# A fused attention, expert and convolution kernel: convolution banks read in halves, row moments in pieces, other banks for the experts' outputs and other places for the routing's links

### What is the reference?

```python
def _L1_xattn_ref(k, v, q, ssm_kernel, D, head_dim):   # k = v = context, q = layernorm(x)
    ...
    kv = jnp.einsum('bhil,bhjl->bijhl', k_, v_)
    kv_f = jnp.fft.rfft(kv, n=fft_size)
    kernel_f = jnp.fft.rfft(ssm_kernel, n=fft_size)
    y = jnp.fft.irfft(kv_f * kernel_f, n=fft_size)[..., :L]
    out = y + kv * D[None, None, None, :, None]
    out = jnp.einsum('bijhl,bhil->bjhl', out, q_)
    ...

def _L1_ffn_ref(x, gate_w, expert_bias, shared_w1, shared_w2, routed_w1, routed_w2):
    ...
    capacity = max(1, int(CAPACITY_FACTOR * T / E_r))          # 4096 / 7
    shared_sum = jax.vmap(_ffn, in_axes=(None, 0, 0))(flat_x, shared_w1, shared_w2).sum(0)
    aff = jax.nn.sigmoid(flat_x @ gate_w + expert_bias)
    _, topk_idx = jax.lax.top_k(aff, TOP_K)                    # 2 of 7
    ...
    _, sel_idx = jax.lax.top_k(score, capacity)                # the best tokens of each expert
    ...
    out = jax.vmap(_ffn)(inp, routed_w1, routed_w2)
    routed_sum = jnp.zeros_like(flat_x).at[sel_idx].add(out * w[:, :, None])
    return (shared_sum + routed_sum).reshape(B, S, D)
```

### Which lines change?

- Where a unit is followed by one other turn and then a unit (`halved`), its banks are read in two halves: near terms of two banks, copies of two banks, then the other two. The next unit of the set starts when the first half is copied, and waits for the second before its third bank.
- The row moments of a tile, four in one go behind one unit, are taken two behind each of two units, and their aggregation behind a third. The inverse on GpSimd and the normalisation on ScalarE come one unit later.
- The five output tiles of a routed expert go to banks 6, 7, 2, 3, 6 and no longer 6, 7, 6, 7, 6.
- The links of the routing stand at other places: empty links after some steps, one link inside each block's output products, counts ahead of the block's product on VectorE; the low part of the hidden values stands ahead of or behind the link; the first two slot transposes move up into the last block.
- In the second sublayer, two pieces of the next weights share one load semaphore, and each waits for both loads.

```diff
...
-                stage2_loaded = [signal(f"stage2_loaded{i}") for i in range(len(stages2))]
+                pairs2 = [signal(f"stage2_pair{i}_loaded") for i in range(len(stages2) // 2)]
+                stage2_loaded = [pairs2[i // 2] for i in range(len(stages2))]
...
+                def pair_loaded_by(piece):
+                    return 16 * sum(loads_of(i) for i in range(piece // 2 * 2, piece // 2 * 2 + 2))
...
-                            act.wait_ge(stage2_loaded[b], loaded_by(b, len(stages2)))
+                            act.wait_ge(stage2_loaded[b], pair_loaded_by(b))
...
-                            dve.wait_ge(stage2_loaded[b], loaded_by(b, len(stages2)))
+                            dve.wait_ge(stage2_loaded[b], pair_loaded_by(b))
...
+            halved = [turns[i][1] for i in range(len(turns) - 2)
+                      if turns[i][0] == "unit" and turns[i + 1][0] != "unit" and turns[i + 2][0] == "unit"]
+
+            def halves(n):
+                return [slice(0, KB // 2), slice(KB // 2, KB)] if n in halved else [slice(0, KB)]
...
-                    if old and old[0] == "unit":
+                    split = kind == "unit" and old and old[0] == "unit" and old[1] in halved
+                    if split:
+                        pe.wait_ge(copied_half, halved.index(old[1]) + 1)
+                    elif old and old[0] == "unit":
                         pe.wait_ge(copied, old[1] + 1)
...
                         for o in range(KT):
+                            if split and o == KT // 2:
+                                pe.wait_ge(copied, old[1] + 1)
...
                 def copy_unit(n):
                     y = set_4d(("unit", n))
-                    act.wait_ge(near_done, n + 1)
                     act.wait_ge(crossed, n - 1)
-                    act.run.copy(yx[n % 2][:, :, 12:44], y[:, :, 0:4 * HR])
-                    act.run.copy(yx[n % 2][:, :, 0:12], y[:, :, 20:4 * HR]).then_inc(copied, 1)
+                    for part in halves(n):
+                        whole = part.stop == KB
+                        if whole:
+                            act.wait_ge(near_done, n + 1)
+                        else:
+                            act.wait_ge(near_half, halved.index(n) + 1)
+                        act.run.copy(yx[n % 2][:, part, 12:44], y[:, part, 0:4 * HR])
+                        act.run.copy(yx[n % 2][:, part, 0:12], y[:, part, 20:4 * HR]).then_inc(copied if whole else copied_half, 1)
...
-                        if n >= READY and n % 8 == 5:
+                        if n >= READY and n % 8 == 6:
                             normalise((n - READY) // 8)
...
+                    for part in halves(n):
+                        nk = part.stop - part.start
+                        q = qx[g % 2][:, n % 2, part, :]
+                        f = terms[n % 2][:, part, :, :]
+                        dve.run.tensor_tensor(f[:, :, :, 0:4], y[:, part, 0:4 * HR].rearrange("p n (i d) -> p n i d", d=4),
+                                              window(q, 0, [[16, nk], [1, HR], [1, 4]]), ALU.mult)
+                        far = y[:, part, 4 * HR:NP_]
+                        dve.run.tensor_tensor(window(f, 4, [[HR * HR, nk], [4 * HR, 2], [HR, 4]]),
+                                              far.unsqueeze(2).broadcast_to([P, nk, 2, 4]),
+                                              window(q, 4, [[16, nk], [4, 2], [1, 4]]), ALU.mult
+                                              ).then_inc(near_done if part.stop == KB else near_half, 1)
...
-                def statistics(r):
+                def tile_moments(r, js):
                     dve.wait_ge(tiles_added, r + 1)
-                    dve.wait_ge(row_normalised, r - 1)
-                    for j in range(BLK):
+                    for j in js:
                         ins = dve.run.bn_stats(bn[:, j, :], xl_of[r][:, j, :])
                     dve.settle(ins)
+
+                def statistics(r):
+                    dve.wait_ge(row_normalised, r - 1)
                     for j in range(BLK):
...
-                        if n >= READY and n % 8 == 3:
+                        if n >= READY and n % 8 in (3, 4):
+                            tile_moments((n - READY) // 8, range(n % 8 % 3 * 2, n % 8 % 3 * 2 + 2))
+                        elif n >= READY and n % 8 == 5:
                             statistics((n - READY) // 8)
...
-                        if n >= READY and n % 8 == 4:
+                        if n >= READY and n % 8 == 5:
                             inverse((n - READY) // 8)
...
             links = [([("affinity", 1), ("rank", SEEN // 8)], []), ([("mask",)], [])]
-            links += [([], [])] * 6 + [([], [("score_turn",)])]
+            links += [([], [])] * 6 + [([], [("score_turn",)]), ([], [])]
             links += [([("count", i)], [("total", i)]) for i in range(len(BITS))]
-            links += [([("final",)], [("final_total",)]), ([("choose",)], [("place",)]), ([("number",)], [("slots_turn",)]),
-                      ([("slots",)], [])]
+            links += [([("final",)], [("final_total",)]), ([("choose",)], []), ([], [("place",)]),
+                      ([("number",)], [("slots_turn",)]), ([("slots",)], []), ([], [])]
             for c in range(2 * TOKT // HOT):
                 links.append(([("hot", c)], [("table", c - 1)] if c else []))
+                if c in (2, 5):
+                    links.append(([], []))
             links.append(([], [("table", 2 * TOKT // HOT - 1)]))
             links.append(([("ids",)] + [("gather", e, i) for e in range(2) for i in range(NT)], []))
             links = iter(links)
...
                 for part in range(8):
                     f, half_, piece = part // 4, 1 - part // 2 % 2, part % 2
-                    before_part, after_part = next(links, ([], []))
+                    if part % 4 == 0:
+                        low_made = (blk or part) and before_part and before_part[0][0] != "count"
+                        if low_made:
+                            order.append(("hidden_low", blk, 0) if part else ("hidden_low", blk - 1, 1))
+                    elif part % 4 == 1 and (blk or part > 1) and not low_made and before_part and before_part[0][0] != "count":
+                        order.append(("hidden_low", blk, 0) if part > 1 else ("hidden_low", blk - 1, 1))
+                        low_made = True
                     order += before_part
-                    if part % 4 == 0 and (blk or part):
-                        order.append(("hidden_low", blk, 0) if part else ("hidden_low", blk - 1, 1))
+                    if part % 4 == 1 and (blk or part > 1) and not low_made:
+                        order.append(("hidden_low", blk, 0) if part > 1 else ("hidden_low", blk - 1, 1))
                     order.append(("hidden", blk, f, half_, piece))
                     order += after_part
+                    before_part, after_part = next(links, ([], []))
+                    if part % 4 == 3 and before_part and before_part[0][0] == "count":
+                        order += before_part
+                        before_part = []
+                    if blk == NBLK - 1 and part in (4, 5):
+                        order.append(("slot_turn", 0, part - 4))
                     if part % 4 == 3:
                         order.append(("product", blk, f))
                     if part == 1 and blk:
                         for j in range(BLK):
+                            if j == 2:
+                                order += before_part
                             order.append(("out", blk - 1, j))
+                            if j == 2:
+                                order += after_part
+                                before_part, after_part = next(links, ([], []))
                             if j:
                                 order.append(("out_add", blk - 1, j - 1))
                             order += later[j:j + 1]
@@ -1831,8 +1885,7 @@
...
-            order.append(("hidden_low", NBLK - 1, 1))
-            order += [("slot_turn", 0, i) for i in range(NT)]
+            order += [("slot_turn", 0, 2), ("hidden_low", NBLK - 1, 1), ("slot_turn", 0, 3), ("slot_turn", 0, 4)]
...
                 elif name == "routed":
-                    banks.plan((name, *at), 6 + at[1] % 2)
+                    banks.plan((name, *at), (6, 7, 2, 3, 6)[at[1]])
...
```

More of the change, by code:

```diff
@@ L1356, in build_program @@
             copied = signal("convolved_copied")
+            near_half = signal("near_terms_of_first_half_done")
+            copied_half = signal("first_half_copied")
             near_done = signal("near_terms_done")
@@ L1495, in near_terms @@
                     y = set_4d(("unit", n))
-                    q = qx[g % 2][:, n % 2, :, :]
-                    f = terms[n % 2][:, :, :, :]
                     dve.wait_ge(convolved, n + 1)
@@ L1554, in vector_convolution @@
                         if n >= HT:
+                            tile_moments(n, range(BLK))
```

(1 more changed line is left out.)

### What did one profiled run look like?

How to read it: one execution, slowest core, us unless ns; L and a number is a source line. 1 busy time by engine, 2 the same in 40 slices (tenths; PEclk the granted TensorE clock), 3 DMA queues, 4 the chain that set the end, 5 groups by cost and what they waited for, 6 DMA issues and landing times. The chain is left out here.

```text
span 2044.3 us, 35178 instructions
## 1 busy us (share of the span) xinstructions
PE 1912.9 (94%) x13798; PEld 1629.1 (80%) x13798; DVE 1396.4 (68%) x2817; ACT 802.7 (39%) x1484; POOL 641.8 (31%) x507
## 2 busy tenths in 40 slices
PE   5799999999999999999999996999989989988997
PEld 3588888888888888999999995776777687767886
DVE  7778888888887866555555552788866847784554
ACT  5545555555455533122222212444534443232332
POOL 2433443333333330000000001776755620002553
PEclk6799999999999999999999997999999978998999
DMA  4211211111222133323223214535443443324774
GB/s 153 87 62 64 73 63 63 63 63 74 73 72 81 46 112 99 110 94 104 89 98 104 93 63 157 183 109 168 146 124 113 134 174 117 124 83 145 179 179 61
DMA packets 111752, 214.66 MB, mean 105 GB/s; under 512 B 14243, under 2 KB 34787, under 8 KB 110563
## 3 DMA queue, kind: packets, MB, share of 16 engines
q1 hardware_dynamic: 104194, 195.30, 28.4%
q0 software_dynamic: 7392, 17.11, 4.1%
HBM read 136.11 MB, written 76.34 MB: 104 GB/s over the span
## 5 line engine op out<-in xcount | busy, mean ns | idle before, releaser
L1415 PE MATMUL psum<-kv,toep 128*128 128x288 f32 x1280 | 328.3, 419 | 40.5 <-ACT yx L1463 24.3
L1415 PEld LDWEIGHTS psum<-kv,toep 128*128 128x128 f32 x1280 | 249.3, 196 | 117.0 <-ACT yx L1463 30.4
L168 PE MATMUL psum<-xn_t_h,w_gate_h 128*128 128x256 f32 x768 | 232.9, 303 | 1.3 <-DVE xn_th L293 1.3
L168 PE MATMUL psum<-xn_t_h,w_up_h 128*128 128x256 f32 x768 | 217.6, 283 | 0.0
L169 PE MATMUL psum<-xn_t_l,w_up_h 128*128 128x256 f32 x768 | 217.5, 283 | 0.0
L170 PE MATMUL psum<-xn_t_h,w_gate_l 128*128 128x256 f32 x768 | 217.5, 283 | 0.0
L169 PE MATMUL psum<-xn_t_l,w_gate_h 128*128 128x256 f32 x768 | 217.3, 283 | 0.0
L170 PE MATMUL psum<-xn_t_h,w_up_l 128*128 128x256 f32 x768 | 216.7, 282 | 0.0
L161 POOL TENSOR_TENSOR rstd<-rstd,minus_half 128x2 f32<-128x2 f32 x48 | 35.2, 733 | 520.3 <-DVE rstd L157 520.3
L276 ACT ACTIVATE xn_th<-psum 128x256 f32<-128x256 f32 x192 | 73.8, 384 | 312.1 <-PE psum L170 311.0
L1077 POOL TENSOR_SCALAR_AFFINE_SELECT operands<-operands 128x512 f32<-128x512 f32 x128 | 93.9, 733 | 320.9 <-ACT operands L820 320.9
(11 more groups left out here) (313 smaller groups left out, 4820.0 us busy)
## 6 DMA issues: line engine op xcount, KB each, us to landing
toep<-ssm_padded_scratch SPq DMA_DIRECT2D x64, 256.0 KB, 3.5
kx<-in_ctx_pairs SPq DMA_DIRECT2D x32, 384.0 KB, 4.4
x_scratch<-x_all SPq DMA_DIRECT2D x21, 512.0 KB, 2.8
x_all<-in_x SPq DMA_DIRECT2D x16, 512.0 KB, 3.8
operands<-in_ctx_t SPq DMA_DIRECT2D x16, 512.0 KB, 4.9
xn_t_scratch<-xn_t_h SPq DMA_DIRECT2D x16, 512.0 KB, 2.7
xn_t_scratch<-xn_t_l SPq DMA_DIRECT2D x16, 512.0 KB, 3.6
xn_t_h<-xn_t_scratch SPq DMA_DIRECT2D x16, 512.0 KB, 3.7
```

The source lines that it names most:

```text
L168: pe.run.matmul(out, lhs[0], rhs[0], start=first, stop=False)
L1415: ins = pe.run.matmul(out, w[:, (o - k) * P:(o - k + 1) * P], pairs, start=(k == 0), stop=(k == o))
```

### What were the times without the change?

| | before |
|---|---|
| median of 3 runs | 2039.91 us (2039.51 to 2041.14) |
| profiled execution | 2046.15 us |
| its span | 2044.3 us |
| TensorE matmul busy | 1912.9 us (94%) |
| VectorE busy | 1396.4 us (68%) |
| ScalarE busy | 802.7 us (39%) |
| GpSimd busy | 641.8 us (31%) |
| mean granted TensorE clock | 0.959 |

### Did it help?

The kernel now needs 1.3% less time.

| | before | after |
|---|---|---|
| median of 4 runs each | 2040.38 us (2039.51 to 2041.14) | 2015.23 us (2009.54 to 2016.73) |
| ratio | | 0.9872, 95% interval 0.9856 to 0.9889 |
| profiled execution / its span | 2046.15 / 2044.3 us | 2015.19 / 2013.5 us |
| mean granted TensorE clock | 0.959 | 0.960 |

The kernel became 25.2 us faster by the medians, 1.3%.

What follows compares the result with a forecast made beforehand. TensorE was taken to bound the kernel, so time is won only by removing its waits: 9 + 9 + 2 + 5 + 6 = 31 us, less 4 for waits that come back, forecasting 2013 us, between 2003 and 2026.

Steps and rivals of the forecast that it cites:

- Reading in halves: Convolution, around a tile's transposes: shorter chain of near terms and copies, some 1.1 us less at each of eight places, 9 us.
- Moments in pieces: Convolution: two moments cost 1.2 us per unit, about VectorE's slack, so nearly all six other waits go, about 9 us.
- waits that come back: Whole kernel: 4 us taken off the summed gain for waits that come back elsewhere.
- Clock given back: Convolution: removing the wait before a 6.81 us unit may give 2 us; last stage: some 2 us of slower matmuls go.
- The first count: Last stage: its 3.33 us wait goes with the empty link ahead, with some 2 us of slower matmuls; 5 in the sum.
- the rest of the links: Moved links, slot transposes and low parts: give perhaps 3 us and cost perhaps as much.
- Routed banks: Routed experts: five different output places take away most of the 7.0 us for their evacuation; 6 in the sum.
- The paired load wait: Load waits: pairing costs nothing, as the loads come long before.
- The other side: VectorE pushed past its slack, gathered rows late for earlier slot transposes: 2048 us; chance of slower 0.04.

### Why was the prediction right?

**The main cause.** TensorE does the same matmuls and stands less. The sum of its waits fell by about 14 us in the convolution (24.3 to 10.7 us), by 7.0 us in the routed experts (that stage is 8.5 us shorter), and by some 3 us in the shared expert's stage (16.8 and 17.9 us in two executions of the old order, 12.8 to 16.3 in six of the new one). Undone one at a time, the reading in halves gave 6.9 us of convolution waits back, the moments in pieces 8.4, and the routed banks 8.5 us of their stage; the order of the last stage took 4.3 us more by the ratio, in an interval that includes nothing. That is about 28 us. The measured gain is 25.2 us, with 22.6 to 29.4 by the interval of the ratio. 2013 us was forecast, and 2015.2 measured. That it came so near is in part luck: the convolution's 14 us (9 and 9 less 4) are the waits that went, but the banks were sized 2.5 us too low and the halves 2 too high, and the clock's share differed between executions by as much.

**Reading in halves, 9 us expected: right, a little too high.** Eight places at 1.1 us were counted. Behind a tile's transposes the wait fell from 1.54 to 0.68 us, 0.86 at each of six places. The mis-sized part is the start of the copy: the near terms of the first half end 0.8 us sooner behind the start of the transposes than those of the whole set, but ScalarE is still copying the query, and its copy starts only 0.25 us sooner; the other 0.6 us are the shorter copy itself. Smaller instructions also have a price: a half of the near terms takes 0.69 us on VectorE where the whole takes 1.22, so two halves are 0.16 us longer. The Trainium skill, on the page VectorE: DVE Perf Modes (section The TRN2 errata — SBUF-src ops pay a fixed extra latency per instruction), gives (N+151)/0.96 ns for a float32 tensor_tensor add on N elements, 691 ns for 512; the near terms are a product that reads PSUM, and in this trace they take the same 0.69 us. The two places behind the rows' transposes were not of the same kind: one wait there was 3.13 us and the other 1.54, and with the halves out it was 2.48 and 2.49, because the moved aggregation of the moments (1.21 us and two smaller steps) stands ahead of the near terms on VectorE.

**Moments in pieces, 9 us expected: right in size, with a new wait in it.** The waits of 1.62 to 2.25 us three units behind a tile are gone, 10.4 us in six places, as two moments (1.28 us) fit into VectorE's slack. In return TensorE waits 1.14 us in three places for GpSimd's pair products, 3.4 us, and 0.45 us twice for turned rows. The forecast kept 4 us for waits that come back without naming them; in the convolution they were 4.3. The cause of the three was shown: with the inverse of the row norms put behind the pair products, the three waits went, and 2.57 us twice at the router logits came instead.

**Clock given back, 2 us in the convolution and 2 behind the first count: it does come back, but not in each execution.** The forecast read it from one unit of 6.81 us behind a wait of 2.25, at a granted clock of 0.74, a mix of the two levels 1.2 and 2.4 GHz. From the first tile's transposes on, four of the kernels have waits of 2.2 us or more for ScalarE's copy ahead of a unit, ten in all: behind six the unit took 6.6 to 6.8 us, behind four it ran at full clock (5.12 us behind 3.13 of waiting). Where the waits were shorter, as in the changed convolution, no unit behind one was slow. So the old order lost 3.2 us this way in one execution and nothing in the other, with both convolution parts out. Behind the first count the granted clock was 0.83 over 10 us in both executions of the old order. In the new order it was full at that place in four executions and 0.83 in two, both of them behind a wait of 2.4 us for the low hidden part; the same work took 1.5 us longer there than in a third execution with that wait and full clock. The forecast's 2 us for the convolution lies between its two cases, the 2 behind the first count a little above the 1.5; no one execution could have priced either.

**The first count, 3.3 us and its clock: the wait went, and some of it stayed under another name.** The count waits no more, but near that place the first output product now waits for the low hidden part, which VectorE finishes then: 1.54 us in the profiled execution after, and nothing to 2.4 us in the five others of the new order. The output products wait 5.1 us for their banks, because the routing's tables and the low parts of the rows stand between their evacuations on VectorE. The new order as a whole took 5.1 us from the stage in the pair of executions that differ in it alone, where 5 were forecast for the first count, and the rest of the links was taken to even out; but another execution of the new order took 171.3 us for this stage, as long as the 171.0 with the old one. Its size is not shown.

**Routed banks, 6 us expected of 7.0: too low.** The forecast spoke of five output places; there are four banks, as the last tile goes to the first one's again. All six waits of 1.17 us went and the stage is 8.5 us shorter, the same in both directions when the banks alone were put back (161.18 and 152.68 us). The forecast took the bracketed idle time for the price. Matmuls that follow each other overlap, and a wait costs that overlap too: 1.42 us at each of six places, which is 8.5. The Trainium skill, Perfetto Trace Analysis (section Optimizing Tensor Performance, Matmuls), says that independent matmul groups should rotate through different PSUM banks so that their evacuation overlaps the next group; this trace agrees: with two banks in turn 7.0 us of waits, with four none.

**The paired load wait, no cost expected: nothing speaks against it.** The convolution's first unit starts at 1262.2 us before and between 1260.4 and 1263.7 in the seven traces with the pair. It was not undone by itself.

**The other side did not come.** VectorE's slack held, and the transposes of gathered rows and the product behind them wait 1.9 and 1.1 us after the change where they waited 2.0, 0.6 and 1.1 before.

**What stays open.** By the ratios, taking the pieces out cost 15.5 us, and taking out halves and pieces together 12.4, with intervals of about 5 and 6 us each way. The waits explain 8.4 and 14.5. What is left is of the size by which the clock differed between executions of the same convolution, so whether the order of the units has a part in it is not settled. Nor is the size of what the last stage's order is worth.

### What carries over to other kernels?

Where one engine is 94% busy, list its waits place by place and sum them by kind. Here such a list, with a few us taken off, forecast 2013 us where 2015 came. In the changed convolution the waits repeated between executions to 0.06 us where the stage's length differed by 3.3; in the shared expert's stage they did not (12.8 to 16.3 us). Price a change by the waits, add the overlap that each wait costs (here a quarter of a microsecond beyond 1.17), and price a clock effect from several executions or give it a range.

A small step that is moved off one engine's path lands in front of something on another: look at what stands next in that engine's order, here the pair products behind 1.4 us of row norms. And where a few output tiles alternate between two banks while others are free, use the free ones: here that gained 8.5 us for one line, and no wait came in its place.

### What did the runs show of the hardware that was not expected?

The same convolution, with the same waits to 0.06 us, took 255.3 to 258.6 us in three executions: the stage less its waits was 244.6, 247.9 and 247.9 us. Over all the orders it went from 244.6 to 252.6, and did not follow the sum of the waits: 247.6 us with 25.2 us of waits, 252.0 with 12.7. It followed the granted clock of the stretch: 0.97 in the four traces with 248.9 to 252.6 us, 0.98 in the two with 247.9, 0.99 in the two with 244.6 and 247.6. A unit of 20 matmuls stood at 4.9 to 5.1 us or, behind a wait of 2.2 us or more for ScalarE's copy, in six of ten places, at 6.6 to 6.8; behind the router's small matmuls three units took 16.4 to 17.6 us where three took 14.8 elsewhere, and in one execution 14.8 at one of these places too. This spread of several us is as large as the single parts of the change, which is why the stages' waits and not the medians tell the convolution's parts apart.
